# One maximum for both heads of a pair, over two neighbouring score banks

## The diff under test

The two score banks become one PSUM tensor of 128 x 2 x 512. In every even slot one VectorE instruction reduces both banks and writes two neighbouring columns of the negated maxima; odd slots have no maximum. The matmuls of the scores count once for a pair, and both exponentials of a pair wait for that pair's one maximum. Which banks are used, when the scores wait and everything else stay as they are.

```diff
-        psS = [ctx.enter_context(nc.psum_tensor(f"psS{i}", [P, SEQ], F32)) for i in range(NS)]
+        psS = ctx.enter_context(nc.psum_tensor("psS", [P, NS, SEQ], F32))
...
             def exp(g):
-                act.wait_ge(max_ready, g + 1)
+                act.wait_ge(max_ready, g // 2 + 1)
                 if g >= NP:
                     act.wait_ge(turned, g - NP + 1)
-                act.activation(probs[:, g % NP, :], psS[g % NS][:], ACT.Exp, bias=nmax[:, g % 8:g % 8 + 1],
+                act.activation(probs[:, g % NP, :], psS[:, g % NS, :], ACT.Exp, bias=nmax[:, g % 8:g % 8 + 1],
                                scale=1.0).then_inc(probs_ready, 1)
...
             def row_max(g):
-                dve.wait_ge(scores_ready, g + 1)
-                dve.tensor_reduce(nmax[:, g % 8:g % 8 + 1], psS[g % NS][:], AX.X, ALU.max,
+                dve.wait_ge(scores_ready, g // 2 + 1)
+                dve.tensor_reduce(nmax[:, g % 8:g % 8 + 2], psS[:], AX.X, ALU.max,
                                   negate=True).then_inc(max_ready, 1)
...
             for s in SLOTS:
-                if 0 <= s < NU:
+                if 0 <= s < NU and s % 2 == 0:
                     row_max(s)
...
-                first, second = psS[g % NS], psS[(g + 1) % NS]
...
                 for qp, kp in (("hi", "lo"), ("lo", "hi"), ("hi", "hi")):
                     start, stop = kp == "lo", qp == kp
-                    one = pe.matmul(first[:], q[qp][upper], k[kp][upper], start=start, stop=stop)
-                    two = pe.matmul(second[:], q[qp][lower], k[kp][lower], start=start, stop=stop)
-                one.then_inc(scores_ready, 1)
+                    pe.matmul(psS[:, 0, :], q[qp][upper], k[kp][upper], start=start, stop=stop)
+                    two = pe.matmul(psS[:, 1, :], q[qp][lower], k[kp][lower], start=start, stop=stop)
                 two.then_inc(scores_ready, 1)
```

More of the change, by code:

```diff
@@ L822, in _ @@
             dve.wait_ge(lohi_filled, 1)
-            chain(dve.tensor_reduce(lohi[:], psS[0][:, 0:6 * NT].rearrange("p (n k e) -> p n e k", k=3, e=2),
+            chain(dve.tensor_reduce(lohi[:], psS[:, 0, 0:6 * NT].rearrange("p (n k e) -> p n e k", k=3, e=2),
                                     AX.X, ALU.add))
@@ L1106, in _ @@
             for n in range(NT):
-                ins = pe.matmul(psS[0][:, 6 * n:6 * n + 6], onehotT[:, n, :], tmm_b[:].rearrange("q k e -> q (k e)"),
+                ins = pe.matmul(psS[:, 0, 6 * n:6 * n + 6], onehotT[:, n, :], tmm_b[:].rearrange("q k e -> q (k e)"),
                                 start=True, stop=True)
```

## What the kernel has to compute

```python
def _L0_attn_ref(x, Wq, bq, Wk, bk, Wv, bv, Wo, bo):
    ...
    q = x @ Wq + bq
    k = x @ Wk + bk
    v = x @ Wv + bv
    ...
    scores = jnp.einsum('bdsh,bdth->bdst', q, k) / SCALE
    weights = jax.nn.softmax(scores, axis=-1)
    feats = jnp.einsum('bdst,bdth->bdsh', weights, v)
    feats = feats.transpose(0, 2, 1, 3).reshape(B, S, F)
    return feats @ Wo + bo
...
x = x + _layernorm(_L0_attn_ref(_layernorm(x, axis=-1), ...), axis=-1)
x = x + _layernorm(_L0_ffn_ref(_layernorm(x, axis=-1), ...), axis=-1)
```

## Where the time went without the edit

| | us |
|---|---|
| median of 3 runs | 242.33 |
| lowest and highest run | 241.99, 243.17 |
| profiled execution, its own time | 242.59 |
| profiled execution, span of the trace | 240.8 |
| TensorE matmuls, busy | 185.0 (77%) |
| TensorE weight loads, busy | 141.7 (59%) |
| VectorE, busy | 177.0 (74%) |
| ScalarE, busy | 120.8 (50%) |
| GpSimd, busy | 63.4 (26%) |

### Profiler output for the unedited kernel

The page is one execution under the profiler, slowest core; times in us unless marked ns, Lnnn a source line. Parts: engine busy times, 40 slices in busy tenths (PEclk is TensorE's granted clock), DMA queues, the critical chain, the costliest instruction groups (busy, mean ns, idle before and its releaser), DMA issues.

```text
span 240.8 us, 5321 instructions
## 1 busy us (share of the span) xinstructions
PE 185.0 (77%) x2006; PEld 141.7 (59%) x2006; DVE 177.0 (74%) x482; ACT 120.8 (50%) x223; POOL 63.4 (26%) x146
## 2 busy tenths in 40 slices
PE   2699689999899999989999999998969965420000
PEld 2677466687667867777668787766747753210000
DVE  2639954566786477889965897688777788979895
ACT  2524665554557644656675445756647443200390
POOL 0210100000212003623240134036126245360780
PEclk9979999999999999999999999999999996555555
DMA  5941000000000000000000000000000000000027
GB/s 160 240 136 69 1 0 3 0 4 0 3 0 3 0 3 0 3 1 3 3 1 3 1 3 0 4 0 3 0 3 0 3 4 1 0 0 0 0 87 263
DMA packets 5177, 6.06 MB, mean 25 GB/s; under 512 B 2080, under 2 KB 3488, under 8 KB 5152
## 3 DMA queue, kind: packets, MB, share of 16 engines
q1 hardware_dynamic: 4464, 5.56, 7.2%
q10 hardware_dynamic: 688, 0.17, 0.4%
HBM read 3.63 MB, written 2.10 MB: 24 GB/s over the span
## 4 chain that ended last, share of the span: by engine, by line
PE 46%; DVE 23%; ACT 10%; issue 9%; DMA 4%; SPq 3%; POOL 3%; POOLq 1%; ACTq 0%; DVEq 0%
PE psS L1027 10%; PE psT L1045 10%; PE psV L1058 8%; DVE nmax L638 7%; PE psX L930 4%; PE psX L932 4%; PE psX L931 4%; DMA x_in<-in_L_attn_x 4%; ACT probs L511 3%; ACT rows_b L564 3%; ACT probsT L518 3%; DVE x_in L903 2%; PE psX L963 2%; DVE st L697 1%; DVE nsl L728 1%
## 5 line engine op out<-in xcount | busy, mean ns | idle before, releaser
L511 ACT ACTIVATE probs<-psS,nmax 128x512 f32<-128x512 f32 x64 | 44.1, 689 | 59.4 <-DVE nmax L638 59.1
L638 DVE TENSOR_REDUCE nmax<-psS 128x1 f32<-128x512 f32 x64 | 43.7, 685 | 34.8 <-PE psS L1028 23.1
L1045 PE MATMUL psT<-cst,probs 128*128 128x128 f32 x256 | 41.5, 285 | 4.3 <-ACT probsT L518 4.3
L1058 PEld LDWEIGHTS psV<-V,probsT 128*64 128x64 f32 x1024 | 35.2, 137 | 16.1 <-issue 13.7
L1058 PE MATMUL psV<-V,probsT 128*64 128x65 f32 x1024 | 44.1, 228 | 0.0
L518 ACT COPY probsT<-psT 128x512 f32<-128x512 f32 x52 | 30.2, 581 | 5.0 <-PE psT L1045 4.7
L1045 PEld LDWEIGHTS psT<-cst,probs 128*128 128x128 f32 x256 | 26.8, 140 | 9.7 <-issue 5.7
L1027 PE MATMUL psS<-k_lo,q_hi 64*128 64x512 f32 x32 | 15.8, 494 | 8.3 <-ACT probs L511 7.8
L360 POOL TENSOR_SCALAR vt<-mvx 128x4 f32<-128x4 f32 x4 | 0.9, 232 | 57.4 <-DVE mvx L578 57.4
L1028 PE MATMUL psS<-k_lo,q_hi 64*128 64x512 f32 x32 | 15.9, 496 | 0.0
L367 POOL TENSOR_SCALAR vt<-mva 128x2 f32<-128x2 f32 (+1 forms) x9 | 2.1, 238 | 51.8 <-DVE mva L578 51.6
(11 more groups left out here) (161 smaller groups left out, 453.9 us busy)
## 6 DMA issues: line engine op xcount, KB each, us to landing
out_dram<-x_in SPq DMA_DIRECT2D x8, 256.0 KB, 2.4
x_in<-in_L_attn_x SPq DMA_DIRECT2D x3, 512.0 KB, 3.4
x_in<-in_L_attn_x SPq DMA_DIRECT2D x2, 256.0 KB, 3.8
wq<-in_L_attn_Wq SPq DMA_DIRECT2D x1, 256.0 KB, 5.2
wk<-in_L_attn_Wk SPq DMA_DIRECT2D x1, 256.0 KB, 5.6
wv<-in_L_attn_Wv SPq DMA_DIRECT2D x1, 256.0 KB, 5.9
wo<-in_L_attn_Wo SPq DMA_DIRECT2D x1, 256.0 KB, 5.7
cst<-in_shape_constants ACTq DMA_DIRECT2D x1, 160.0 KB, 3.7
```

The costliest lines, as they stand in the source:

```text
L511: act.activation(probs[:, g % NP, :], psS[g % NS][:], ACT.Exp, bias=nmax[:, g % 8:g % 8 + 1], scale=1.0).then_inc(probs_ready, 1)
L638: dve.tensor_reduce(nmax[:, g % 8:g % 8 + 1], psS[g % NS][:], AX.X, ALU.max, negate=True).then_inc(max_ready, 1)
L1045: ins = pe.transpose(psT[:, k * P:(k + 1) * P], probs[:, g % NP, k * P:(k + 1) * P], ident)
L1058: ins = pe.matmul(psV[n % 2][rows, h * (DH + 1):(h + 1) * (DH + 1)], probsT[:, g % NP, k * P + DH * e:k * P + DH * e + DH], V[:, b % 2, k, ...
```

## On the chip

Slower: a run takes 3.2% more time than it did.

| | before, us | after, us |
|---|---|---|
| median | 242.16 | 249.56 |
| profiled execution, its own time | 242.59 | 250.69 |
| profiled execution, span of the trace | 240.8 | 248.9 |

The change made the kernel slower: the ratio after to before is 1.032, with an interval of 1.0254 to 1.0385. The forecast was 237.3 us, faster, with a range up to 241.0.

A forecast was written before the change was run, and what follows sets the result against it. TensorE was taken to set the pace from 18 to 184 us, its idle time being the ceiling. Of 7.8 us of waits, 5.2 would go: 242.3 - 5.2, given as about 237.3 us, range 234.3 to 241.0.

The forecast's parts named there:

- the lateness of the first exponential: First exponential and even slots' other VectorE steps come some 0.53 us later; a new short TensorE wait should be rare.
- the loop from scores to scores: From one pair's scores to the next: floor near 3.8 us, against about 3.2 with a prompt second maximum; pairs 5.2 apart.
- strongest counter-case: Lateness of 0.53 us reaches TensorE in ten of 32 pairs, 5.3 us; only 3.9 us goes; about 243.7 us; slower 0.10.
- the wait of the scores for the exponentials: TensorE's ten waits for the previous pair's exponentials, 7.8 us, laid to VectorE's order; about two thirds, 5.2 us, would go.
- 2.75 us from the maximum to free banks: Pair's chain from scores to free banks: 1.22 + 0.69 + 0.69 us and gaps, about 2.75 us, whatever VectorE does next.
- The price of the joint instruction: On VectorE, joint maximum 1.22 us against 1.37 for two; 32 instructions and about 4.8 us less, not added to the gain.
- what follows the last pair would only move earlier: Work behind the last score pair should only move earlier; no size of its own was given.

## Review

### Why the prediction was wrong

**The main cause.** The joint maximum delivers the first head's maximum 0.54 us later (1222 ns against 685). ScalarE takes its work in the order of the program, and behind the first exponential stands the copy that empties the only PSUM bank for the transposes of an older unit. That copy came 0.54 us later too, and TensorE, which sets the pace, waited for it: 13.4 us in 17 waits against 4.3 us in 16. That is 9.1 us more, in a kernel that became 7.4 us slower (242.16 to 249.56 us). With two separate maxima at the same place, each releasing its own exponential, this wait was 4.6 us and the kernel took 239.95 us; with the same two maxima but both exponentials waiting for the second, it was 14.5 us and the kernel took 249.6 us.

**That the lateness of the first exponential would rarely matter: this step failed.** The prediction gave the lateness its right size, 0.53 us, but put it at nothing in its sum, since it looked at the loop from scores to scores, whose floor it set at 3.8 us, under the mean distance of 5.2. The lateness went another way: from the maximum to the exponential, to ScalarE's copy behind it, and to the second transposes, which need the bank that the copy empties. Between the scores and these transposes TensorE has about 1.9 us of other work (the multiplication with the values, twice, and the first transposes). So before the change it already waited 0.22 to 0.25 us for the copy in fifteen of the 32 pairs, which leaves no slack there. After it these fifteen waits are 0.78 to 0.86 us. The distance from scores to scores grew by 0.53 to 0.59 us in twelve of 31; in five of the fifteen pairs a shorter wait for the exponentials made up for a part or all of it. The 4.3 us of waits for the copy were in the trace of the kernel before and were not in the sum. The prediction's own strongest counter-case, 243.7 us, had the right kind of cause and was too small: it counted ten late pairs and 5.3 us, where the wait for the copy rose by 9.1 us. The forecast is also 0.2 us off its own sum, as 242.3 - 5.2 is 237.1, which changes nothing in the outcome.

**That the wait of the scores for the exponentials would go:** the mechanism was right for six of the ten waits. Two thirds of 7.8 us, 5.2 us, had been put down; it fell from 7.8 to 3.9 us, so this term was oversized by 1.3 us. All ten had been laid to VectorE's order, in which the second head's maximum stands behind other steps. The six that came from there went, 4.2 us. Of the four that stayed, three come from ScalarE's order, where a cast of 1.08 us stands ahead of the second exponential, and an earlier maximum doesn't help. The prediction's 2.75 us from the maximum to free banks also left out the copy that ScalarE makes between the two exponentials; at one pair it was 3.12 us to the next scores. The gain can be had by itself: two maxima one behind the other, without a joint instruction, took 239.95 us against 242.2 before, a ratio of 0.9897 (0.9849 to 0.9945). So placing the second maximum ahead of the slot's other steps is what gains, and releasing the first exponential only after both is what loses.

**The price of the joint instruction** was right: 1222 ns measured, 1.22 us estimated, and VectorE's maxima take 4.6 us less, with 4.8 estimated. Dropping 32 instructions saves 0.15 us each; the Trainium skill, in "Perfetto Trace Analysis", section "Optimizing Scalar/DVE Operations", has about 0.125 us of access overhead for a VectorE operation on PSUM, and the trace's 2 x 685 - 1222 = 148 ns is near it. The same section says that grouping can help where the engine is saturated, and that where VectorE or ScalarE aren't but cause gaps on other engines, "breaking up instructions may allow work to be completed sooner". By that rule the change could lose. The runs agree: VectorE was busy 31.3 of the 40 us from 100 to 140 before the change, and breaking the joint instruction up brought 249.56 down to 239.95 us.

**That what follows the last pair would only move earlier** failed too. Behind the last scores the trace has 1.5 us more after the change than before it, and 3.1 us more with the two separate maxima, where a stretch at the granted clock of 0.50 lies in that part. What holds the rest of it was not followed.

**The clock.** In the profiled execution the granted clock fell to 0.50 from 32 to 35 us, after TensorE had idled 1.8 of the 3 us from 29 to 32, and the distance between the two score pairs there was 7.59 us instead of 6.10. That is 1.5 us of this trace. The run in which both exponentials waited for the second of two maxima lost as much as the change with the clock at the upper level there, so the loss does not need it. Nor is it shown that the late exponential brought it about: in that run TensorE idled 1.55 of the 3 us from 28 to 31 and kept its clock, and with the copy ahead of the exponential the clock fell to 0.50 all the same, from 34 to 36 us. The three other executions of the change have a higher mean granted clock (0.905 to 0.907, against 0.900) and spans 1.1 to 1.5 us shorter, so the 7.4 us between the medians need not hold this term.

**A second proof of the path.** With the joint maximum kept, and only the copy moved ahead of the first exponential on ScalarE, the kernel took 239.28 us against 242.2 before, and the wait for the copy fell from 13.4 to 1.5 us. So here the joint instruction can stay, if what stands behind its consumer isn't urgent. How much of that gain the copy's move would bring without it was not run.

### What to carry to other kernels

When two instructions are joined, the first result comes as late as the second: list everything that stands behind the first result's consumer in its engine's order, not only the consumer. A short wait that recurs in many rounds, here 0.22 to 0.25 us in fifteen of 32 pairs, marks a path without slack: here the lateness fed into it was paid in full at each of the fifteen. VectorE did not set the pace in this kernel. There the place of the second maximum was worth 1%, and 32 instructions less were worth nothing that showed: joined it took 249.56 us, and with two maxima and both exponentials waiting 249.6.

### What was not expected of the hardware

One instruction that reduces 128x1024 over two neighbouring PSUM banks runs at the rate of the single ones: 1222 ns against 685, which is 1.05 ns an element and 0.15 us fixed. A lateness of half a microsecond on ScalarE, which is busy 48% of the span, cost the kernel 3.2%. At one place TensorE's lower clock, for about 3.4 us, went with 1.5 us more between two score pairs.
